# Attention gate: one fused read of the projection bank on VectorE, no half copy on ScalarE

## The edit

ScalarE no longer writes the half copy; the tile `g_half` is gone. VectorE forms the gate as (tanh + 1) * z, with z read from the two PSUM banks, one instruction for each bank, and it is VectorE that frees these banks now. The work moves in VectorE's order: the product `yt * gate` of the sequence before stands ahead of `double(i, 3)` instead of behind `keep_band(i, 8)`, and the new gate follows directly, also ahead of `double(i, 3)`. The gate left the place between `keep_band(i, 16)` and `double(i, 5)`. The missing factor of a half goes into the scale and offset of the group norm, halved once before the rounds.

```diff
@@ VectorE @@
+                    if c:
+                        bk.emptied(dve, "g1", i - 1)
+                        bk.emptied(dve, "yt0", i - 1)
+                        bk.emptied(dve, "yt1", i - 1)
+                        v.tensor_tensor(yt[:], yt[:], gate[:], ALU.mult).then_inc(s["gated"], 1)
                     if b:
+                        upto(dve, "gated", i)
+                        dve.wait_ge(s["tanh_made"], CC * i + CC)
+                        for k in range(CC):
+                            ps = bk.filled(dve, f"g{k}", i)
+                            ins = v.scalar_tensor_tensor(gate[:, k, :], gt[:, k, :], 1.0, ps, ALU.add, ALU.mult)
+                            ins.then_inc(bk.e(f"g{k}"), 1)
                         double(i, 3)
                         keep_band(i, 8)
-                    if c:
-                        dve.wait_ge(s["gate_made"], i)
-                        bk.emptied(dve, "yt0", i - 1)
-                        bk.emptied(dve, "yt1", i - 1)
-                        v.tensor_tensor(yt[:], yt[:], gate[:], ALU.mult).then_inc(s["gated"], 1)
...
                     if b:
                         double(i, 4)
                         keep_band(i, 16)
-                        upto(dve, "gated", i)
-                        bk.emptied(dve, "g0", i)
-                        bk.emptied(dve, "g1", i)
-                        v.scalar_tensor_tensor(gate[:], gt[:], 1.0, gh[:], ALU.add, ALU.mult
-                                               ).then_inc(s["gate_made"], 1)
                         double(i, 5)
@@ ScalarE @@
+                ac(sh.vecs[:, 2:4, :], sh.vecs[:, 2:4, :], ACT.Copy, scale=0.5).then_inc(vecs_halved, 1)
+                act.wait_ge(vecs_halved, 1)
...
                     if b:
-                        upto(act, "gate_made", i)
+                        bk.emptied(act, "g1", i - 1)
                         for k in range(CC):
-                            ps = bk.filled(act, f"g{k}", i)
-                            ac(gt[:, k, :], ps, ACT.Tanh, scale=0.5)
-                            ac(gh[:, k, :], ps, ACT.Copy, scale=0.5).then_inc(bk.e(f"g{k}"), 1)
+                            ac(gt[:, k, :], bk.filled(act, f"g{k}", i), ACT.Tanh, scale=0.5).then_inc(s["tanh_made"], 1)
```

More of the change, by code:

```diff
@@ L969, in attention @@
         gt = a_("g_tanh", [P, CC, T])
-        gh = a_("g_half", [P, CC, T])
         gate = a_("gate", [P, CC, T])
@@ L995, in attention @@
         bk = Banks(sh, own)
-        names = ("x_var x_rstd xn_made xx_made xxx_made xs_made decay_made gate_made multiplied copied "
+        names = ("x_var x_rstd xn_made xx_made xxx_made xs_made decay_made tanh_made multiplied copied "
                  "tot_made s_made y_var y_rstd y_centred yn_made gated z_var z_rstd z_scale x_scale zn_made row_made top_made "
@@ L1005, in attention @@
         mask_step = sh.sem("mask_step")
+        vecs_halved = sh.sem("vecs_halved")
         def upto(eng, name, count):
@@ L1313, in step @@
                         mix(i + 1, MIXING[:8])
-                    if b:
-                        double(i, 3)
-                        keep_band(i, 8)
                     if c:
-                        dve.wait_ge(s["gate_made"], i)
+                        bk.emptied(dve, "g1", i - 1)
                         bk.emptied(dve, "yt0", i - 1)
@@ L1321, in step @@
                         v.tensor_tensor(yt[:], yt[:], gate[:], ALU.mult).then_inc(s["gated"], 1)
+                    if b:
+                        upto(dve, "gated", i)
[4 more added lines that the diff above has]
+                            ins.then_inc(bk.e(f"g{k}"), 1)
+                        double(i, 3)
+                        keep_band(i, 8)
                     if a:
```

## What the kernel has to compute

```python
xg = x + xx * (time_maa_g + m[4])
g  = jax.nn.silu(xg @ Wg)              # silu(z) = z * sigmoid(z) = z/2 * (1 + tanh(z/2))
y  = _wkv6(r, k, v, w, u)              # (b, t, h, n)
yn = ((y - mu) / jnp.sqrt(var + LN_EPS)).reshape(b, t, c) * ln_w + ln_b
return yn * g @ Wo
```

## The kernel as it stood

| | before |
|---|---|
| median of 3 runs | 1202.68 us (1201.52 to 1203.04) |
| profiled execution | 1202.98 us, span 1201.3 us |
| TensorE matmul busy | 997.2 us, 83% |
| VectorE busy | 792.7 us, 66% |
| ScalarE busy | 413.7 us, 34% |
| GpSimd busy | 594.0 us, 49% |
| mean granted TensorE clock | 0.921 |

### Profiler output for the unedited kernel

How to read it: one execution, slowest core, us unless ns; L and a number is a source line. 1 busy time by engine, 2 the same in 40 slices (tenths; PEclk the granted TensorE clock), 3 DMA queues, 4 the chain that set the end, 5 groups by cost and what they waited for, 6 DMA issues and landing times. The chain is left out here.

```text
span 1201.3 us, 23090 instructions
## 1 busy us (share of the span) xinstructions
PE 997.2 (83%) x7348; PEld 810.9 (68%) x7349; DVE 792.7 (66%) x1756; ACT 413.7 (34%) x748; POOL 594.0 (49%) x774
## 2 busy tenths in 40 slices
PE   4724899999992789999999999996541799999995
PEld 3724799999981357675757667675531699999994
DVE  6775467777762456878778696876239277777774
ACT  1130343434340135262534535252112134343431
POOL 5462466666654413617172644613218266666663
PEclk9999999999995789999999999997555699999997
DMA  7930111212110010020201101010125112121110
GB/s 246 380 114 1 50 62 50 63 51 64 52 32 23 13 36 19 1 73 1 71 15 55 52 17 52 1 54 1 53 92 196 35 49 60 56 61 51 57 43 11
DMA packets 46026, 72.49 MB, mean 60 GB/s; under 512 B 7693, under 2 KB 32653, under 8 KB 45968
## 3 DMA queue, kind: packets, MB, share of 16 engines
q1 hardware_dynamic: 28560, 38.16, 9.1%
q0 software_dynamic: 8960, 25.18, 6.9%
q10 hardware_dynamic: 8448, 8.39, 2.0%
HBM read 48.12 MB, written 25.95 MB: 62 GB/s over the span
## 5 line engine op out<-in xcount | busy, mean ns | idle before, releaser
L695 PE MATMUL ps_y<-wo_high,hidden_t_high 128*128 128x256 f32 x560 | 163.7, 292 | 5.2 <-DVE hidden_t_low L626 5.2
L695 PE MATMUL ps_y<-wo_low,hidden_t_high 128*128 128x256 f32 x560 | 157.6, 282 | 0.0
L695 PE MATMUL ps_y<-wo_high,hidden_t_low 128*128 128x256 f32 x560 | 157.6, 281 | 0.0
L695 PE MATMUL ps_h<-w_high,xn_t_high 128*128 x280 | 118.6, 424 | 0.4 <-issue 0.3
L1115 POOL TENSOR_TENSOR x_mixed<-x_mixed,xn_t 128x512 f32<-128x512 f32 x80 | 97.1, 1250 | 42.3 <-DVE x_mixed L1235 42.3
L1132 POOL TENSOR_TENSOR y_rstd<-y_var,minus_half 128x16 f32<-128x16 f32 x8 | 23.7, 2966 | 186.7 <-DVE y_var L1271 186.7
L695 PE MATMUL ps_h<-w_low,xn_t_high 128*128 x280 | 112.3, 401 | 0.0
L695 PE MATMUL ps_h<-w_high,xn_t_low 128*128 x280 | 112.1, 400 | 0.0
L695 PEld LDWEIGHTS ps_y<-wo_high,hidden_t_high 128*128 128x128 f32 x560 | 106.7, 191 | 6.0 <-issue 6.0
L762 ACT ACTIVATE xn_t_high<-ps_xt 128x256 fp32r<-128x256 f32 x70 | 27.0, 385 | 237.1 <-PE ps_xt L705 237.1
L777 ACT ACTIVATE hidden_t_high<-ps_ht 128x512 fp32r<-128x512 f32 x140 | 76.3, 595 | 90.3 <-PE ps_ht L727 90.3
(11 more groups left out here) (199 smaller groups left out, 2331.3 us busy)
## 6 DMA issues: line engine op xcount, KB each, us to landing
stage<-in_L_ffn_W SPq DMA_DIRECT2D x8, 1024.0 KB, 10.0
rows_after_attention<-row_out SPq DMA_DIRECT2D x8, 1024.0 KB, 4.3
x_in<-in_L_attn_x SPq DMA_DIRECT2D x8, 512.0 KB, 4.6
rows_of_x<-xn ACTq DMA_DIRECT2D x8, 512.0 KB, 6.6
rows_of_x<-x_in ACTq DMA_DIRECT2D x8, 512.0 KB, 9.8
b<-in_L_ffn_b SPq DMA_DIRECT2D x8, 512.0 KB, 11.1
x_in<-after_ffn SPq DMA_DIRECT2D x8, 512.0 KB, 3.9
row_out<-after_ffn SPq DMA_DIRECT2D x8, 512.0 KB, 3.9
```

Source lines behind the costliest of these rows:

```text
L695: m = mm.matmul(out_, lhs, rhs, start=first and n == 0, stop=last and n == 3 * len(pairs) - 1)
```

## Measured

New time over old: 1.0112, so slower.

The changed kernel is slower: 1213.23 us median (1211.71 to 1215.76, 4 runs) against 1202.1 us for the kernel before (1194.62 to 1203.04, 4 runs on the same chip). The ratio is 1.0112, with a 95% interval of 1.0066 to 1.0157.

What follows compares the result with a forecast made beforehand. The prediction took TensorE, busy 51.6 us of each 54, to bound the attention rounds. A loss of 1.3 us in each of seven rounds, 9.1 us, with round 0 adding nothing or a few tenths, gave 1211.5 us, range 1206.5 to 1216.

Steps and rivals of the forecast that it cites:

- the chain that causes it: Product and gate on VectorE ahead of double 3 delay d1, the copy of band 8, o1 and band 16: 1.3 us a round.
- the loss per round: Rounds that hold both product and gate: band 16 starts at about 673.7 instead of 672.40, 1.3 us each.
- That TensorE sets the round, and taking away the late gate gives nothing: Late in the round: VectorE still waits 2.22 us for TensorE behind the 1.21 us gate, so removing it ends nothing earlier.
- the strongest way to the other side: VectorE's order sets the round; eight times 1.1 us gives about 1194 us; chance of faster by over 0.2%: 0.05.
- That VectorE stands idle until ScalarE has written yn_t: Ahead of double 3: VectorE, free at about 661.6, idles until yn_t ends at 665.40, as before, set by TensorE's transposes.
- That the decay projection starts 1.2 us late, for bank 6: d1 opens in bank 6, freed by the first gate instruction at about 668.2; starts about 668.25 instead of 667.03.
- That the wait for the masked copy of band 8: o1, in p8's bank 0, can start only when that copy ends, at about 671.9; adds 0.1 us.
- Seven rounds with the loss: Seven rounds hold both parts and lose 1.3 us each; round 0, without product, adds nothing or a few tenths.
- The lower bound's condition: GpSimd's traffic no longer slows the product, which takes about 1.2 us instead of 1.96; loss halved, lower bound 1206.5 us.
- The sums: Whole kernel: 1.3 us in each of seven rounds is 9.1 us, giving a forecast of 1211.5 us.

## Looking back

### Why the prediction was right, and where its terms were not

The forecast was 1211.5 us with 1206.5 to 1216, slower with 9 chances in 10; measured were 1213.23 us against 1202.1, ratio 1.0112 (1.0066 to 1.0157). The direction and the chain that causes it were forecast rightly. That the size fits so well is partly luck: the loss per round was forecast too small (1.3 us for 1.9), the number of such rounds too large (seven for six and a part), the clock was left out, and the parts outside the six rounds ran 3.2 us shorter.

The main cause of the slowdown: in every round the change put yn's product with the gate and the two gate instructions on VectorE ahead of double 3 and of the masked copy of band 8, and the second half of the output projection can only open in the PSUM bank that this copy frees. The copy ends 32.1 us into the round instead of 26.0, TensorE had wanted the bank at about 30.5, and its band 16 starts 34.12 us in instead of 32.24. Full-clock rounds went from 54.15 to 56.05 us, and six rounds grew so. By parts: with the old gate and the product alone moved ahead of double 3 a round took 55.02 us; with the changed kernel's gate cut to 4 of each 512 tokens in its new place, 55.03 us. So the product's place is worth 0.87 us a round and the gate's length behind it 1.0.

Point by point:

- That TensorE sets the round, and taking away the late gate gives nothing: right. Cutting that gate of the kernel before to 4 of each 512 tokens left the time at a ratio of 1.0012 (0.9971 to 1.0052), and VectorE waited 1.00 us for TensorE instead. So the strongest way to the other side, 1194 us through a gate that leaves VectorE's critical order, did not exist.
- That VectorE stands idle until ScalarE has written yn_t, since TensorE's transposes set that: right; it waited 3.77 us, and yn_t came no earlier.
- That the decay projection starts 1.2 us late, for bank 6, and that this is the loss: the step that failed. It started 0.94 us late, and that wait costs nothing as long as the later bank is later still. Two runs with the same double 3, at 27.8 us into the round, but with the decay projection at 25.9 and at 27.3, have equal rounds, 55.02 and 55.03 us. TensorE meets the later bank anyway.
- That the wait for the masked copy of band 8, which ends late behind double 3, adds 0.1 us: the term that was mis-sized, and it is the whole loss, 1.88 us a round. The forecast had named the chain and put the copy's end at 31.7 us into the round; it ended at 32.1. The product was shorter than forecast (1.54 for 1.96 us), but a gap of 0.25 us stood between it and the gate, and double 3's two parts took 0.62 and 2.12 us, where the kernel before had shown 0.23 and 1.51. The rest of the difference is that the second half of the output projection, started on its own, took 1.99 us and not half of 3.62.
- Seven rounds with the loss: six grew so. Round 7 has no decay projection and grew by 0.8 us, and the last round, with the rest of the work of the last sequence, gave back 1.6 at a higher clock.
- The lower bound's condition, a product that GpSimd does not slow, did not come: it took 1.54 us, against 1.23 in round 7, where no such addition runs beside it. The sums were rounded down a little: 1202.7 and 9.1 make 1211.8.
- What the forecast left out is TensorE's granted clock. In the profiled execution three middle rounds of the changed kernel held a stretch at 1.2 GHz in place of 2.4, against one before; to the start of round 7 that is 12.5 us of loss, of which 6 times 1.9 us is the chain. The rest, about 1 us, is of the size of the difference between forecast and measurement.

VectorE's stretched instructions are told by the profile: product and double 3 have both inputs in SBUF and ran beside GpSimd's additions. Both sides pay. Of GpSimd's additions of a round, all of one size, most took 1.09 us; in the kernel before the fourth took 2.08, begun during double 3 (663.39 to 664.90), and the sixth 2.07, begun during the product (666.02 to 667.98):

```profile
663.78 2.08 POOL L1115 TENSOR_TENSOR x_mixed<-x_mixed,xn_t 128x512 f32<-128x512 f32 x1
...
666.86 2.07 POOL L1115 TENSOR_TENSOR x_mixed<-x_mixed,xn_t 128x512 f32<-128x512 f32 x1
```

The durations fit one reading: the instruction that began second stood still until the first had ended. In the changed kernel GpSimd's eighth addition began at 674.30 and took 1.08 us, and double 3, begun at 674.35, ended 1.09 us behind it, at 676.47: the time that was left of the addition and then nearly its own 1.23. So how long VectorE's instruction takes depends on where in an addition it begins.

In the new place, ahead of double 3, the old gate, reading two SBUF tiles, took 1.83 us, against 1.21 in its late place, and the new one, reading tanh from SBUF and z from PSUM, 1.28. The Trainium skill, in "GPSIMD Engine Reference", section Specifications, says that GpSimd's SBUF interfaces are shared with VectorE, with contention for VectorE instructions that have two SBUF inputs; these durations agree.

### What to carry to other kernels

When a product must wait for a PSUM bank, follow that bank to the last instruction of its reader, and count every instruction that was put ahead of it on the reader's engine; of two late banks on one chain only the later one cost here. Put work that waits for another engine (here the product with yn_t) behind the work that frees a bank, not ahead of it. But if that work frees a bank itself, as the new gate does, moving it back costs as well: behind the copy of band 8 it gave 1227.87 us. And take the durations of the moved instructions from a place with the same neighbours: reading one operand from PSUM kept the gate at 1.28 us where two SBUF operands made it 1.83.

### What the runs showed of the hardware

- A stall of TensorE can cost more than its length. With the new gate put behind the copy of band 8, TensorE stood 3.55 us ahead of the decay projection, and part of what followed ran at 1.2 GHz: rounds grew by 3.6 us, where the decay projection's start was only 1.9 us late. With the gate in its old form and its new place, TensorE stood 3.61 us ahead of the second half of the output projection, which then took 3.68 us instead of 1.99, at a mean granted clock of 0.56.
- The length of the stall alone does not tell it. With the masked copy of band 8 left out, TensorE's stall ahead of the decay projection was 2.57 us, and the projection took 3.78 us in each of the four middle rounds; in the changed kernel the stall was 2.56 us in round 4 and the projection took 1.98, and in round 3 they were 2.58 and 2.87. Even in the kernel before, stalls of 1.61 to 1.63 us came with a projection of 3.67 us in round 3 and of 1.98 in rounds 2, 4 and 5. What decides between the two is open. The Trainium skill, in "TensorE: Matmul & The Clock Gate", Part 1, says that the throttled level is the default and that activity releases it, and that what one kernel shows varies from run to run; that the lower level was met behind stalls, and in some rounds of one execution only, agrees.
- An idle VectorE speeds GpSimd up. Before, GpSimd's fourth addition took 2.08 us beside double 3. With the product moved ahead of double 3, VectorE waited 3.77 us for yn_t in that stretch, and the first five additions took 1.09 us each; the fifth was ready 1.0 us earlier. Where ScalarE freed bank 6, the decay projection then started 25.9 us into the round instead of 26.9.
